# Second experts: the last batch's routing and part B's table in one piece behind group 1

**Profile.** The page is one execution under the profiler, slowest core; times in us unless marked ns, Lnnn a source line. Parts: engine busy times, 40 slices in busy tenths (PEclk is TensorE's granted clock), DMA queues, the critical chain, the costliest instruction groups (busy, mean ns, idle before and its releaser), DMA issues. The chain is left out here.

```text
span 1326.2 us, 20848 instructions
## 1 busy us (share of the span) xinstructions
PE 1057.7 (80%) x7039; PEld 634.9 (48%) x7039; DVE 843.3 (64%) x2172; ACT 527.9 (40%) x832; POOL 474.7 (36%) x468
## 2 busy tenths in 40 slices
PE   5773218952589999998989999898876699988995
PEld 4662116841234444444444444443245588876553
DVE  3757770032676788687887878879416854567565
ACT  1331004422026555665556665565552122322133
POOL 3101017326504600253104530143443530774775
PEclk8985558985559999998999999999878899999997
DMA  4224003321321311231121213353124455663123
GB/s 111 64 64 154 1 6 105 109 64 38 109 63 25 94 39 39 51 104 41 40 56 41 94 54 86 80 140 133 47 79 154 132 167 153 183 180 96 50 54 84
DMA packets 111908, 112.19 MB, mean 85 GB/s; under 512 B 17445, under 2 KB 95013, under 8 KB 108773
## 3 DMA queue, kind: packets, MB, share of 16 engines
q1 hardware_dynamic: 74054, 72.00, 18.8%
q0 software_dynamic: 12048, 25.71, 7.0%
q10 hardware_dynamic: 25704, 13.18, 3.6%
HBM read 65.22 MB, written 41.94 MB: 81 GB/s over the span
## 5 line engine op out<-in xcount | busy, mean ns | idle before, releaser
L2119 DVE TENSOR_REDUCE maxima<-psum 128x1 f32<-128x512 f32 (+4 forms) x624 | 390.7, 644 | 116.3 <-PE psum L1938 63.3
L2056 ACT ACTIVATE probs<-psum 128x1024 f32<-128x1024 f32 (+3 forms) x384 | 300.3, 809 | 282.2 <-PE psum L1953 218.0
L1933 PE MATMUL psum<-ka,qa 75*128 75x512 bf16 (+3 forms) x528 | 166.6, 347 | 24.0 <-DVE maxima L2119 13.8
L1966 PE MATMUL psum<-probs,v_wide 128*32 128x512 f32 (+3 forms) x1536 | 167.9, 510 | 0.0
L114 POOL DMA_INDIRECT f_got<-expert_out,dense x128 | 128.2, 1002 | 98.9 <-DMA expert_out<-g_y 45.5
L1426 POOL DMA_INDIRECT sorted<-x_rows,to_row x76 | 74.9, 985 | 210.4 <-ACT probs L2056 112.1
L1949 PE MATMUL psum<-qa,ka 78*128 78x512 bf16 (+3 forms) x528 | 143.3, 335 | 4.1 <-DMA qa<-max_parts 2.3
L2451 ACT ACTIVATE g_silu<-psum 128x512 f32<-128x512 f32 x80 | 47.7, 596 | 212.5 <-PE psum L2362 142.7
L2362 PE MATMUL psum<-w_gu,g_xT 128*128 x384 | 101.5, 410 | 29.8 <-DVE g_h L2507 27.9
L1362 POOL DMA_INDIRECT w_gu<-expert_out,to_row x64 | 64.9, 1014 | 163.6 <-ACT probs L2056 104.3
L1933 PEld LDWEIGHTS psum<-ka,qa 75*128 75x128 bf16 x528 | 46.6, 99 | 127.6 <-DVE maxima L2119 96.7
(11 more groups left out here) (326 smaller groups left out, 1723.8 us busy)
## 6 DMA issues: line engine op xcount, KB each, us to landing
g_rows<-sorted SPq DMA_DIRECT2D x192, 64.0 KB
expert_out<-g_y ACTq DMA_DIRECT2D x48, 256.0 KB, 2.5
qa<-q_steps SPq DMA_DIRECT2D x30, 192.0 KB
ka<-k_steps SPq DMA_DIRECT2D x10, 576.0 KB
w<-in_W SPq DMA_DIRECT2D x16, 256.0 KB, 3.0
w_gu<-in_gu SPq DMA_DIRECT2D x4, 1024.0 KB, 10.4
sorted<-blank SPq DMA_DIRECT2D x64, 64.0 KB
q_steps<-w_gu SPq DMA_DIRECT2D x12, 256.0 KB
```

Of the source, the lines that this page charges most:

```text
L1933: mm = pe.matmul(bank[:, h * width:(h + 1) * width], qa[b][0:ROWS_MAX, h0 + h, qt * P:(qt + 1) * P], ka[b][0:ROWS_MAX, h0 + h, seg * HALF: ...
L1966: mm = pe.matmul(B[OUT][32 * h:32 * (h + 1), q0 - c * HALF:HALF], v_wide[s.buf][:, j, h, PAD * (1 - c):PAD * (1 - c) + 32], probs[k % PRIN ...
L2056: act.activation(probs[k % PRING][:, 2 * pair:2 * pair + 2, 0:w], PS[:, 2 * pair:2 * pair + 2, 0:w], ACT.Exp).then_inc(exps, 1)
L2119: dve.tensor_reduce(maxima[:, seg, h0:h0 + heads, qt], bank[:, 0:heads * width].rearrange("p (h k) -> p h k", h=heads), AX.X, ALU.max).the ...
```

**Starting point.**

| what | value |
|---|---|
| time, median of 3 | 1336.25 us (1334.38 to 1337.47) |
| the profiled execution: its time, its span | 1327.93 us, 1326.2 us |
| busy in the span: PE, DVE, ACT, POOL | 80%, 64%, 40%, 36% |
| granted TensorE clock, whole span | 0.89 |
| 1020 to 1030 us: PE busy, DVE busy | 7.01 us, 9.51 us |
| 1043 to 1060 us: PE busy, DVE busy | 7.17 us, 16.55 us |
| mean of one DVE eviction of a group (hT) | 0.691 us |
| from one group's gate and up matmuls to the next, 1064.78 to 1092.78 us | 4.00 us |

**Computes.**

```python
def _L1_ffn_ref(x, router_w, router_bias, gate_w, up_w, down_w, sgate_w, sup_w, sdown_w):
    flat = x.reshape(B * T, D)                       # 4096 x 128
    logits = flat.astype(jnp.float32) @ router_w.T + router_bias
    scores = jax.nn.softmax(logits, axis=-1)         # 32 experts
    topk_scores, topk_idx = jax.lax.top_k(scores, TOPK)   # TOPK = 4
    topk_scores = topk_scores / jnp.clip(topk_scores.sum(axis=-1, keepdims=True), 1e-12, None)
    h = jax.nn.silu(jnp.einsum('nd,ehd->neh', flat, gate_w)) * jnp.einsum('nd,ehd->neh', flat, up_w)
    expert_out = jnp.einsum('neh,edh->ned', h, down_w)
    sel = jnp.take_along_axis(expert_out, topk_idx[:, :, None], axis=1)
    out = (sel * topk_scores.astype(flat.dtype)[:, :, None]).sum(axis=1)
    out = out + jax.nn.silu(flat @ sgate_w.T) * (flat @ sup_w.T) @ sdown_w.T
    return out.reshape(B, T, D)
```

**Modification.**

`COUNT_AT` goes from 3 to 1, and the queue is drained right after the chain has been put into it. So TensorE counts right behind the logits, before group 2. On VectorE, `choose` is drained in group 1's place, and `place`, `pick`, `part_tiles` and `tile_table` follow at once, all ahead of the copy of group 1's transpose and of group 2's product. `TABLE_AT`, at which TensorE transposes the table and `dense_rows` is put into the queue, stays 8.

```diff
-COUNT_AT, TABLE_AT = 3, 8
+COUNT_AT, TABLE_AT = 1, 8
...
                 for n in range(GROUPS):
                     if n:
                         emit_hT(n - 1)
                         queue.advance(4)
                     emit_h(n)
                     queue.advance(4)
                     if n >= 2:
                         emit_y(n - 2)
                         queue.advance(4)
                     if n == 1:
                         emit_side_vector(dve, S, None, ("logits", LAST, 0))
                         queue.add(soften(dve, S, steps, LAST))
                         queue.drain()
                         queue.add(choose(dve, S, steps, LAST))
                     if n == COUNT_AT:
                         queue.drain()
                         queue.add(place(dve, S, steps, LAST))
                         queue.add(pick(dve, S, steps, LAST))
                         queue.add(part_tiles(dve, S, steps, 1))
                         queue.add(tile_table(dve, S, steps, 1))
+                        queue.drain()
                     if n == TABLE_AT:
                         queue.drain()
                         read_table(1)
```

**Effect.** The edit hardly moved the run time (+0.45%).

The kernel became slower: the ratio of its time to the time before is 1.0045, with a 95% interval of 1.0028 to 1.0063, over 31 runs of each (medians 1337.79 us against 1332.92 us, 4.9 us apart). On 1336.25 us the ratio is 6.0 us. The profiled execution took 1335.77 us, with a span of 1334.0 us; the one before had a span of 1326.2 us.

The account below looks back on a forecast made before the run. TensorE and VectorE were taken to alternate, each group's matmuls waiting for VectorE's h. VectorE's two unbroken pieces and the later steps moved group 9 from 1039.87 to 1045.6, +5.7 carried to the end: 1342.0 us, range 1337.5 to 1346.5.

Parts of the forecast that it names:

- The shift of group 9 reaches the end whole: From group 9 to the end: the program is unchanged, so a later start there delays the end equally.
- The first piece: VectorE after the logits: choice takes 6.0 us, mask done near 1006.4, group 2 starts at about 1007.4, some nine later.
- The second piece: VectorE, positions to table in one piece: 10.8 us from 1007.4 to 1018.2, then group 3 at 1019.7.
- One group at the lower clock: Group 3 after an idle stretch of some 6: slower matmuls, group 4 at 1019.7 + 4.0 + 1.7 = 1025.4.
- Groups 5 to 9 at 4.0 us each and 0.2 for the table: TensorE after group 4: nothing interleaved, these steps put group 9 at 1045.6, against 1039.87.
- Earlier scatters are worth nothing: Last batch's rows are ready about 11 earlier for scattering, but nobody waits for them before group 24: no gain.
- The sum, +5.7 us: Total forecast delay at group 9: start at 1045.6, against 1039.87 in the kernel before.
- The way to the other side: Idle costs no clock and VectorE's chain is denser, 3.5 off; quieter stretch around group 10, 3 more: 1335.5; faster 5%.

**Why the prediction was right.**

The main cause, first. In the changed kernel the last batch's routing, from the softmax to part B's table, is one unbroken chain on VectorE, and TensorE has a single group's work to do beneath it, since every next group needs a product h that VectorE makes. TensorE stands still for 8.14 us ahead of the count and for 7.57 us ahead of group 3; in the 23.9 us from the logits to group 3 it is busy for 7.9 us. Neither change on TensorE moved that start by more than 0.4 us: with the count put behind group 2's matmuls it stood at 23.8 us, and with idle matmuls in the pauses at 24.3 us. Cut into small pieces between the evictions, the same work runs partly beneath TensorE's own 4.0 us per group. Two numbers show it, from one execution each: with 12 more operations of VectorE (5.5 us) the kernel with the interleaved queue lost 2.1 us over them, and the kernel with the drained piece 5.8 us. From the logits to group 9 the change costs 50.14 - 43.33 = 6.8 us, 5.7 of it idle time of TensorE, and in the two profiled executions all of that reaches the end.

- **The shift of group 9 reaches the end whole.** Right for this pair: from group 9 to the end of the span it took 286.3 us before and 286.1 us after. In the other six kernels, with the same program there, it took 285.9 to 287.8 us and once 291.3 us, so an agreement within 0.2 us is partly luck.
- **The first piece, softmax and choice ahead of the count, puts group 2 at 10.9 us behind the start of the logits.** Right: 10.98. But the reason that the delay matters was put a little wrongly. The forecast charged it to the count standing ahead of group 2. With the count moved behind group 2's matmuls group 2 started after 1.8 us, and group 9 came after 50.22 us instead of 50.14. What matters is the choice on VectorE; the delay of group 2 by itself costs nothing.
- **The second piece, positions to table, takes 10.8 us.** Mis-sized by 1.0: it took 11.8 us. The eight evictions were taken out of the interleaved stretch at 0.6 us each, but an eviction between two dependent operations adds less, (15.6 - 11.8) / 8 = 0.48 us. One such place stands in the rows of the last section: the second operation starts 0.95 us behind the first with an eviction in between, against 0.46 us in a chain without one, 0.49 us more for an eviction recorded at 0.68 us. Group 3 came 23.9 us after the logits instead of 23.2, and the pause of TensorE ahead of it, forecast as some 6 us, was 7.57 us.
- **One group at the lower clock, 5.7 us to group 4.** Nearly right: 5.96, with group 3's gate and up matmuls at a granted clock of 0.50. Idle matmuls in the pauses brought group 3's matmuls from 3.77 to 1.99 us and group 9 forward by 1.7 us. The clock isn't the cause of the loss: the kernel before has a slow group there too (group 4, 3.78 us), and over the same matmuls TensorE's busy time rose by only 1.1 us between the two kernels, its idle time by 5.7.
- **Groups 5 to 9 at 4.0 us each and 0.2 for the table.** Right: 20.25 us from group 4 to group 9.
- **Earlier scatters are worth nothing.** Right. GpSimd's last scatter began at 1072.2 us instead of 1081.0, and yet group 24, the first of part B, came 4.3 us after group 23, as it had before (4.2).
- **The sum, +5.7 us.** The trace shows +6.8 by the terms above, the timed runs +6.0 with an interval of 3.7 to 8.4 (the ratio's interval on 1336.25 us). The 1.1 us between forecast and trace are 0.8 up to group 3, mostly the longer second piece, and 0.3 for group 3 itself. Each half of the change alone cost time at group 9 in its one trace: the early count 4.3 us, of which 1.7 came from one more group at the lower clock, and the drain 4.2 us.
- **The way to the other side, by a denser chain and no loss of clock.** It didn't happen: the chain was longer than forecast, not denser, and the granted clock was 0.68 and 0.76 in the two stretches with the pauses. The stretch around group 10, which was to be quieter by 3 us, took 24.7 us from group 9 to group 12 instead of 24.9.

The median came out at 1337.8 instead of 1342.0 mainly because the 1336.25 us that the forecast started from was the median of three runs; over 31 runs the kernel before has 1332.92 us. So it was partly luck that the time itself came within the stated 1337.5 to 1346.5 us, by 0.3 us. The difference was forecast at 0.43% and measured at 0.45%, closer than the interval of 0.28% to 0.63% can tell.

Behind the pause of 7.57 us eight gate and up matmuls took 3.77 us at a granted clock of 0.50, and one group later 1.99 us at 1.00 (windows of the kernel after, 1021.65 to 1025.42 and 1027.61 to 1031.61 us).

**What to carry to other kernels.**

Side work on an engine that another engine waits for at every step should be cut finely enough to fit beneath that other engine's own work; in one piece it cost its full length here, once what lay beneath it had run out (5.8 us for 5.5 us of work, against 2.1 us between the evictions). To price such a piece, follow the waiting engine: find the first operation that it can't start without the piece's engine, and count the whole piece up to there. And finishing a chain early is worth something only if its consumer waits: here the last scatter began 8.8 us sooner, and the first group to use these rows came 47 us behind it (30 us in the kernel before), so nothing was won.

**What the runs showed of the hardware.**

- In the rows below an operation that waits for no other one of VectorE started ahead of the recorded end of the one before. In a chain in which each waits for the semaphore of the one before that isn't seen: in the kernel with 12 more operations in the one piece these twelve, 128x256 each, took 5.54 us, 0.46 each, at a recorded length of 0.43 us (the median). In the interleaved queue an operation of this shape (recorded at 0.43 us) was followed by an eviction after 0.35 us, and that one (recorded at 0.68 us) by the next piece after 0.60 us:

```profile
1025.47 0.43 DVE L1576 TENSOR_TENSOR picked<-onehot,position 128x256 f32<-128x256 bf16 x1
1025.82 0.68 DVE L2507 TENSOR_TENSOR g_h<-psum,g_silu 128x512 f32<-128x512 f32 x1
1026.42 0.41 DVE L1579 TENSOR_REDUCE row<-picked 128x8 f32<-128x256 f32 x1
```

  (Timeline of DVE, kernel before.) The eviction, unrelated to the two operations around it that depend on each other, started 0.35 us behind the first of them, where the next one of the dependent chain started after 0.46 us.
- Whether TensorE is at the lower clock behind a short pause differs from one execution to the next. Ahead of the logits, where all programs are the same, group 1's matmuls took 1.99 us at a granted clock of 1.00 behind a pause of 0.77 us in the kernel before, and 3.78 us at 0.50 behind 0.78 us in the kernel with the drain alone. Behind pauses of about 2 us a group's matmuls took 1.99 us in some traces and 3.51 or 3.60 us in others, at 0.54 and 0.53 (group 5 with 12 more interleaved operations, group 4 with the early count alone), and one such group made the step to the next longer by 1.3 to 1.7 us.
- With the same program up to the logits, that point was reached between 996.5 and 1005.9 us. Against a change of 6 us that spread makes single times useless. The distance between two points of one trace is the better measure, but it moves too, by 1.3 to 1.7 us for each group that happens to run at the lower clock.
